# A GNN kernel on one core: ACT's third high part between the copies, GpSimd's third low part ahead of its sum of the first layer's state, and the first items in another order

## The chip, the core and the metric

The kernel runs on one core of a Trainium2 chip. The core has a matrix engine (TensorE, PE in the profile), a vector engine (VectorE, DVE), a scalar engine (ScalarE, ACT), GpSimd (POOL) and SyncE (SP), which issues all of this kernel's transfers. Each engine works through its own list of instructions in order, and waits between engines are semaphores. The metric is the device time of one execution in microseconds (us).

## What is computed

A layer norm with ReLU, then three layers of a graph network with one GRU cell, for 32 graphs of 512 nodes and 256 features, with the input added at the end:

```python
h = jnp.maximum(_layernorm(x, axis=-1), 0.0)
A = (adj != 0).astype(x.dtype)
for i in range(3):
    m = jnp.einsum('bnd,de->bne', h, weight[i])
    aggr = jnp.einsum('bst,bsd->btd', A, m)
    gi = aggr @ w_ih.T + b_ih
    gh = h @ w_hh.T + b_hh
    r = sigmoid(i_r + h_r); z = sigmoid(i_z + h_z)
    n = tanh(i_n + r * h_n)
    h = (1.0 - z) * n + z * h
return x + h
```

Here `x` is 32 x 512 x 256, `adj` 32 x 512 x 512, `weight` 3 x 256 x 256, `w_ih` and `w_hh` 768 x 256; i_r, i_z, i_n are the thirds of gi, and h_r, h_z, h_n those of gh.

## The kernel before

**Items and pairs.** Graphs go in 16 pairs. An item is one layer of one graph; a pair has six items, q = 0 to 5, in which layer l = q // 2 and graph m = q % 2 alternate, so that a graph's update has the other graph's item to finish in. PE's code for an item is `item` at line 1319. Pairs 1 to 14 are a loop on ACT, DVE and GpSimd; pair 0 and pair 15 are written out.

**Two halves of a number.** Values go to PE as two float16 parts: ACT makes the high part (a copy to float16), GpSimd or DVE the low part (value minus high part), and a product is three matmuls: high by high, low by high, high by low. `nat` and `hT` are the state with nodes or features on the partitions; the transposed state comes by transfers (`DMA_TRANSPOSE`).

**Seven products.** The weights' 2 x 2 blocks are multiplied by Strassen's scheme, in Winograd's form, so that an item needs seven block products and not eight. It takes sums of the state (`th_sb`, four of them) and of the aggregate (`ta_sb`, four: T1, T2, T3, T4), and sums of the weights made once at the start (`form_sb`, `formh_sb`). In PE's order an item is: the aggregation (16 matmuls into `agg_ps`), the products into `a_ps`, `p_ps`, `an_ps`, `pn_ps`, the second block into `b_ps`/`bn_ps` (T2), the **third block** into `b_ps`/`bn_ps` (T3), the products of the fourth into `p_ps`/`pn_ps`, and the **last block** into `b_ps`/`bn_ps` (T4). The third block waits for DVE's shared sum (`u4_ready`, line 1013) and for GpSimd's low part of T3; the last block waits for DVE's corner sum (`c22_ready`, line 1024) and for the low part of T4.

**ACT in an item** (`item`, line 733): gates of the item before, high parts of the aggregate, of the sums T1 and T2, tanh, then the copies of partial results between banks, `copy_m1` (line 658), `copy_m1n` (663), `copy_m5` (668), T4's high part, `copy_m5n` (673), T3's high part (613), then the high part of the renewed state (608).

**DVE in an item**: the sums of the aggregate (926), then the update of the state of the item before: `weigh` (lines 973 and 981) and `renew` (991). In q = 0 and q = 5 the shared sums (1013, 1019) come ahead of `renew`, else `renew` comes first. Then the sums of the state (909, 915, 921), the gates' products (960, 966) and the corner sums (1024, 1029).

**GpSimd in an item** (`item`, line 542): low parts of T1, of two sums of the state (494), of T2; in q = 0 the sum of the first layer's state of graph 1 (`sum_h0`, line 470), in q = 5 that of the next pair's graph 0; low part of T3 (482), low part of the state (476, behind ACT's high part and so behind `renew`), low part of T4 (482), low part of the other two sums (488), and in the last layer the low part of the next pair's normalised input (518).

**The start.** The products of `weight` and `w_ih` are made by PE, copied and scaled by ACT and DVE (lines 817 to 830, 1250), cut into high and low parts (ACT 785, 790, 796, 801; DVE 1149, 1155, 1162, 1168) and added up to forms (DVE 1175; high parts ACT 806, 811; low parts GpSimd 500, 506). `first_item` of each engine interleaves that work with the first item (pair 0, q = 0).

## Time and profile before

| | us |
|---|---|
| median of 3 runs (1778.17 to 1779.9) | 1779.72 |
| the profiled execution | 1774.96 |
| its span, first to last instruction | 1773.2 |

The profile is of one execution. The page has the busy time of each engine; the waits view says for which engine an engine stood idle; the timeline lists instructions in order with their start and length in us. Two numbers in square brackets behind an instruction are the idle time of its engine ahead of it and what ended it. PE's full clock is granted in 99.3% of the span.

### The profile page before, as it was taken

Reading aid. Unit: us, or ns where it says so; the run is one execution under the profiler, and the core shown is the slowest. Engines: PE = TensorE matmul, PEld = TensorE weight load, DVE = VectorE, ACT = ScalarE, POOL = GpSimd, SP = SyncE. Lnnn points to the kernel's source line nnn. Section 1 sums busy time; section 2 is a strip of 40 time slices with the busy share of each in tenths; the row PEclk is TensorE's granted clock in tenths of the full one; section 3 lists DMA queues with packets and bytes.
Section 4 is the critical chain, followed back from the end, with each engine's and each line's share of the span. In section 5 each row is a group of like instructions: output and inputs, shape, how many; then the busy total and the mean of one; then the engine's idle time right before and its main releaser. Section 6 shows DMA issues by size and latency. Waiting matters only on the chain.

```text
span 1773.2 us, 37306 instructions
## 1 busy us (share of the span) xinstructions
PE 1692.4 (95%) x13739; PEld 1346.5 (76%) x13739; DVE 1543.8 (87%) x2801; ACT 1275.1 (72%) x2502; POOL 1049.5 (59%) x820
## 2 busy tenths in 40 slices
PE   8889999999999999999999999999999999999997
PEld 5667877777777787777878777777777868777775
DVE  7798988889888898988889898888988889888877
ACT  5767776777768676776777768676777777868675
POOL 4557566475755657566475655656566475664643
PEclk8999999999999999999999999999999999999998
DMA  4324343433333433343433333433433343433231
GB/s 149 84 66 85 89 90 90 102 90 95 60 96 96 96 84 73 106 90 90 96 96 87 69 96 96 96 84 66 113 80 100 84 99 76 87 91 74 46 79 48
DMA packets 337870, 154.80 MB, mean 87 GB/s; under 512 B 270672, under 2 KB 321104, under 8 KB 337744
## 3 DMA queue, kind: packets, MB, share of 16 engines
q1 hardware_dynamic: 337744, 152.88, 36.5%
q8 instruction: 109, 1.79, 0.4%
q14 instruction: 17, 0.14, 0.0%
HBM read 69.47 MB, written 16.78 MB: 49 GB/s over the span
## 4 chain that ended last, share of the span: by engine, by line
PE 62%; POOL 12%; DVE 11%; ACT 7%; issue 5%; DMA 2%; SPq 0%; DVEq 0%; ACTq 0%; POOLq 0%
PE agg_ps L1353 7%; PE agg_ps L1355 7%; PE b_ps L1306 5%; PE b_ps L1309 5%; PE b_ps L1308 5%; POOL ta_lo L482 4%; PE a_ps L1306 3%; PE a_ps L1309 3%; PE a_ps L1308 3%; PE p_ps L1306 3%; PE p_ps L1308 3%; PE p_ps L1309 3%; POOL nat_lo L518 3%; POOL prod_sb L470 2%; PE bn_ps L1306 2%
## 5 line engine op out<-in xcount | busy, mean ns | idle before, releaser
L482 POOL TENSOR_TENSOR ta_lo<-ta_sb,ta_hi 128x256 f16<-128x256 f32 x384 | 327.0, 852 | 297.4 <-ACT ta_hi L613 295.4
L1353 PE MATMUL agg_ps<-mask,nat_hi 128*128 128x512 f16 x768 | 291.1, 379 | 2.8 <-DMA nat_lo<-hT_lo 2.8
L1355 PE MATMUL agg_ps<-mask,nat_lo 128*128 128x512 f16 x768 | 291.1, 379 | 0.0
L488 POOL TENSOR_TENSOR th_lo<-th_sb,th_hi 128x512 f16<-128x512 f32 x96 | 119.8, 1248 | 261.1 <-ACT th_hi L618 261.1
L476 POOL TENSOR_TENSOR hT_lo<-hT,hT_hi 128x1024 f16<-128x1024 f32 x95 | 202.5, 2132 | 110.5 <-ACT hT_hi L608 110.5
L1306 PE MATMUL b_ps<-th_hi,wh_hi 128*128 128x256 f16 x576 | 157.2, 273 | 47.3 <-POOL ta_lo L482 44.2
L608 ACT ACTIVATE hT_hi<-hT 128x1024 f16<-128x1024 f32 x95 | 100.5, 1058 | 119.8 <-DVE hT L991 119.8
L926 DVE SCALAR_TENSOR_TENSOR ta_sb<-agg_ps,c_sb 128x256 f32<-128x256 f32 x192 | 80.4, 419 | 107.6 <-ACT agg_hi L646 105.8
L637 ACT ACTIVATE n_sb<-n_sb,bih_sb,gate_unscale 128x512 f32<-128x512 f32 (+1 forms) x193 | 155.8, 808 | 21.3 <-DVE n_sb L966 21.0
L627 ACT ACTIVATE r_sb<-stage,bsum,gate_unscale 128x256 f32<-128x256 f32 x96 | 57.4, 598 | 154.6 <-DVE stage L1024 154.6
L613 ACT ACTIVATE ta_hi<-ta_sb 128x256 f16<-128x256 f32 x384 | 159.8, 416 | 6.6 <-DVE ta_sb L926 5.9
L981 DVE TENSOR_TENSOR r_sb<-z_sb,r_sb 128x1024 f32<-128x1024 f32 x95 | 149.0, 1569 | 12.7
L1309 PE MATMUL b_ps<-th_hi,wh_lo 128*128 128x256 f16 x576 | 157.3, 273 | 0.0
L1308 PE MATMUL b_ps<-th_lo,wh_hi 128*128 128x256 f16 x576 | 157.2, 273 | 0.0
L1306 PE MATMUL b_ps<-ta_hi,wx_hi 128*128 128x256 f16 x576 | 157.2, 273 | 0.0
L1308 PE MATMUL b_ps<-ta_lo,wx_hi 128*128 128x256 f16 x576 | 157.0, 273 | 0.0
L1309 PE MATMUL b_ps<-ta_hi,wx_lo 128*128 128x256 f16 x576 | 157.0, 273 | 0.0
L1353 PEld LDWEIGHTS agg_ps<-mask,nat_hi 128*128 128x128 f16 x768 | 75.1, 98 | 84.4 <-DMA nat_lo<-hT_lo 3.9
L1355 PEld LDWEIGHTS agg_ps<-mask,nat_lo 128*128 128x128 f16 x768 | 75.1, 98 | 80.6 <-issue 0.2
L991 DVE SCALAR_TENSOR_TENSOR hT<-n_sb,r_sb 128x1024 f32<-128x1024 f32 x95 | 120.3, 1267 | 3.4
L1306 PE MATMUL a_ps<-agg_hi,wx_hi 128*128 128x256 f16 x384 | 105.0, 273 | 10.2 <-DVE agg_lo L953 7.0
L494 POOL TENSOR_TENSOR th_lo<-th_sb,th_hi 128x512 f16<-128x512 f32 x96 | 111.4, 1160 | 0.0
(237 smaller groups left out, 6106.8 us busy)
## 6 DMA issues: line engine op xcount, KB each, us to landing
adj_in<-adj SPq DMA_DIRECT2D x32, 1024.0 KB, 7.8
x_in<-x SPq DMA_DIRECT2D x32, 512.0 KB, 4.1
x_out<-x SPq DMA_DIRECT2D x32, 512.0 KB, 4.8
out<-x_out SPq DMA_DIRECT2D x31, 512.0 KB, 3.2
nat_hi<-hT_hi SPq DMA_TRANSPOSE x64, 3.1
nat_lo<-hT_lo SPq DMA_TRANSPOSE x64, 3.1
stage<-w_t SPq DMA_DIRECT2D x3, 256.0 KB, 5.7
stage<-wih_t SPq DMA_DIRECT2D x2, 384.0 KB, 4.1
```

What stands on the lines that cost most here:

```text
L476: pool.tensor_tensor(hT_lo[m][(l + 1) % 2][:, :, :], hT[m][:, :, :], hT_hi[m][(l + 1) % 2][:, :, :], ALU.subtract).then_inc(h_lo_ready, 1)
L482: pool.tensor_tensor(ta_lo[:, k, :], ta_sb[:, k, :], ta_hi[:, k, :], ALU.subtract).then_inc(ta_lo_ready[k], 1)
L488: pool.tensor_tensor(th_lo[:, 0:2, :], th_sb[:, 0:2, :], th_hi[:, 0:2, :], ALU.subtract).then_inc(th13_lo_ready, 1)
L613: act.activation(ta_hi[:, k, :], ta_sb[:, k, :], ACT.Copy).then_inc(ta_hi_ready[k], 1)
L637: act.activation(n_sb[:, j, part], pre_sb[:, j, part], ACT.Tanh, bias=bih_sb[:, 2 * DC + j:2 * DC + j + 1], scale=gate_unscale[:, 0:1]).th ...
L981: dve.tensor_tensor(dif_sb[:, :, :], z_sb[:, :, :], dif_sb[:, :, :], ALU.mult).then_inc(zdif_ready, 1)
L991: dve.scalar_tensor_tensor(out=hT[m][:, :, :], in0=n_sb[:, :, :], scalar=H_SCALE, in1=dif_sb[:, :, :], op0=ALU.mult, op1=ALU.subtract).the ...
L1306: pe.matmul(dst[:, s, :], w_hi[:, g, :], x_hi, start=start and s == slots[0], stop=False, skip_group_check=True)
L1308: pe.matmul(dst[:, s, :], w_hi[:, g, :], x_lo, start=False, stop=False, skip_group_check=True)
L1309: last = pe.matmul(dst[:, s, :], w_lo[:, g, :], x_hi, start=False, stop=True, skip_group_check=True)
L1353: pe.matmul(agg_ps[:, j, :], nat_hi[m][:, j, c, :], mask[m][:, c, :], start=c == 0, stop=False)
L1355: mm = pe.matmul(agg_ps[:, j, :], nat_lo[m][:, j, c, :], mask[m][:, c, :], start=False, stop=c == SC - 1)
```

## The change

It changes the order of instructions, not what they compute; in the loop it moves two things:

- ACT makes the high part of T3 between `copy_m1` and `copy_m1n`, not behind `copy_m5n`.
- GpSimd makes the low part of T3 ahead of `sum_h0` in q = 0 and q = 5, not behind it.

In the start and the first items: the high and low parts of the products' two diagonal halves are made one at a time, and PE waits for the first one alone ahead of its first products and for the second later; DVE takes the second graph's statistics ahead of the scaling of the first product, and GpSimd its power (`rstd`) right behind the first graph's low part; GpSimd and ACT take the second graph's normalised input earlier in the first item (ahead of the third form); ACT makes the last raw high parts behind the third form's; the scaling of the second layer's product and its high parts move behind the first item's gates.

```diff
--- before.py
+++ after.py
@@ -526,15 +526,16 @@
 
             def first_item():
                 ta_low(0, 0, T1)
+                formh_low(1)
                 th24_low(0, 0)
+                form_low(1)
                 ta_low(0, 0, T2)
-                rstd(0, 1)
                 formh_low(2)
                 form_low(2)
                 ta_low(0, 0, T3)
+                ln_lo(0, 1)
                 formh_low(3)
                 form_low(3)
-                ln_lo(0, 1)
                 ta_low(0, 0, T4)
                 sum_h0(0, 1, True)
                 th13_low(0, 1)
@@ -546,11 +547,11 @@
                 ta_low(p, q, T2)
                 if first and q % 2 == 0:
                     forms_low(l, 2)
+                ta_low(p, q, T3)
                 if q == 0:
                     sum_h0(p, 1)
                 if q == ITEMS - 1 and not last:
                     sum_h0(p + 1, 0)
-                ta_low(p, q, T3)
                 state_lo(*before(p, q))
                 ta_low(p, q, T4)
                 if q < ITEMS - 1 or not last:
@@ -573,12 +574,11 @@
             rstd(0, 0)
             pool.wait_ge(scales_ready, 4)
             ln_lo(0, 0)
+            rstd(0, 1)
             formh_low(0)
             sum_h0(0, 0, True)
             form_low(0)
-            formh_low(1)
             th13_low(0, 0)
-            form_low(1)
             first_item()
             pair(0, first=True)
             with pool.Fori(1, PAIRS - 1) as p:
@@ -679,10 +679,6 @@
                 act.wait_ge(rz12_ready, items(p, q))
                 z_gate(p_ps, 0, 1)
                 r_gate(p_ps, 0, 1)
-                if weights:
-                    act.wait_ge(wx_scaled, 2)
-                    raw_high_top(weights)
-                    raw_high_last(weights)
                 if forms:
                     act.wait_ge(form_ready, FORMS * (forms + 1))
                     act.activation(wx_hi[:, forms, 3:3 + FORMS, :, :], form_sb[:, :, :, :],
@@ -690,6 +686,11 @@
                 if weights:
                     z_gate(c22_sb, 1, 1)
                     z_gate(a_ps, 0, 0)
+                    act.activation(prod_sb[:, 1, :, :], prod_sb[:, 1, :, :], ACT.Copy,
+                                   scale=wx_scale[:, 0:1]).then_inc(wx_scaled, 1)
+                    act.wait_ge(wx_scaled, 2)
+                    raw_high_top(weights)
+                    raw_high_last(weights)
                 if not last:
                     act.wait_ge(u3_ready, items(p, q))
                     act.wait_ge(u3n_ready, items(p, q))
@@ -703,28 +704,29 @@
 
             def first_item():
                 agg_high_first(0, 0)
+                formh_high(1)
+                raw_high(0, 1)
                 th13_high(0, 0)
                 agg_high_second(0, 0)
+                ta_high(0, 0, T1)
+                form_high(1)
+                ln_center(0, 1)
                 th24_high(0, 0)
-                ta_high(0, 0, T1)
                 ta_high(0, 0, T2)
                 act.wait_ge(b_covered, 2)
                 copy_m1(0, 0)
                 copy_m1n(0, 0)
+                ln_hi(0, 1)
                 formh_high(2)
                 form_high(2)
+                ta_high(0, 0, T3)
+                copy_m5(0, 0)
+                copy_m5n(0, 0)
+                formh_high(3)
+                form_high(3)
                 rawh_high_last()
                 raw_high_last(0)
-                copy_m5(0, 0)
-                copy_m5n(0, 0)
-                ta_high(0, 0, T3)
-                ln_center(0, 1)
-                formh_high(3)
-                form_high(3)
                 ta_high(0, 0, T4)
-                ln_hi(0, 1)
-                act.activation(prod_sb[:, 1, :, :], prod_sb[:, 1, :, :], ACT.Copy,
-                               scale=wx_scale[:, 0:1]).then_inc(wx_scaled, 1)
                 act.wait_ge(biases_ready, 2)
                 act.wait_ge(rz11_ready, 1)
                 r_gate(a_ps, 0, 0)
@@ -747,11 +749,11 @@
                 z_gate(b_ps, 1, 0)
                 act.wait_ge(z_sig[1][0], items(*ended))
                 copy_m1(p, q)
+                ta_high(p, q, T3)
                 copy_m1n(p, q)
                 copy_m5(p, q)
                 ta_high(p, q, T4)
                 copy_m5n(p, q)
-                ta_high(p, q, T3)
                 if l == LAYERS - 1 and not last:
                     ln_hi(p + 1, m)
                 state_hi(*ended, first)
@@ -779,22 +781,25 @@
                 for q in range(1 if first else 0, ITEMS):
                     item(p, q, first, last)
 
+            def raw_high(l, d):
+
+                act.activation(wx_hi[:, l, d, :, :], raw_top(prod_sb[:, l, :, :], d),
+                               ACT.Copy).then_inc(raw_hi_ready, 1)
+
             def raw_high_top(l):
 
                 for d in range(DC):
-                    act.activation(wx_hi[:, l, d, :, :], raw_top(prod_sb[:, l, :, :], d),
-                                   ACT.Copy).then_inc(raw_hi_ready, 1)
+                    raw_high(l, d)
 
             def raw_high_last(l):
 
                 act.activation(wx_hi[:, l, 2, :, :], raw(prod_sb[:, l, :, :], 1, 1),
                                ACT.Copy).then_inc(raw_hi_ready, 1)
 
-            def rawh_high_top():
-
-                for d in range(DC):
-                    act.activation(wh_hi[:, d, :, :], raw_top(whh_sb[:, :, :], d),
-                                   ACT.Copy).then_inc(rawh_hi_ready, 1)
+            def rawh_high(d):
+
+                act.activation(wh_hi[:, d, :, :], raw_top(whh_sb[:, :, :], d),
+                               ACT.Copy).then_inc(rawh_hi_ready, 1)
 
             def rawh_high_last():
 
@@ -830,17 +835,16 @@
             act.activation(whh_sb[:, :, :], whh_sb[:, :, :], ACT.Copy,
                            scale=wh_scale[:, 0:1]).then_inc(wh_scaled, 1)
             act.wait_ge(wh_scaled, 1)
-            rawh_high_top()
-            formh_high(0)
+            rawh_high(0)
             for n in range(8, 10):
                 copy_product(n)
+            formh_high(0)
             act.wait_ge(wx_scaled, 1)
-            raw_high_top(0)
+            raw_high(0, 0)
             form_high(0)
-            formh_high(1)
             for n in range(10, WPRODS):
                 copy_product(n)
-            form_high(1)
+            rawh_high(1)
             first_item()
             pair(0, first=True)
             with act.Fori(1, PAIRS - 1) as p:
@@ -1029,16 +1033,13 @@
                 dve.tensor_tensor(c22n_sb[:, :, :], bn_ps[:, :, :], m5n_sb, ALU.add).then_inc(c22n_ready, 1)
 
             def first_item():
-                first_statistics(1)
-                first_mean(1)
-                for k in (2, 3):
-                    make_formh(k)
-                    if k == 2:
-                        dve.wait_ge(prod_ready, WPRODS)
-                    make_form(0, k)
+                make_formh(2)
+                dve.wait_ge(prod_ready, WPRODS)
+                make_form(0, 2)
+                make_formh(3)
+                make_form(0, 3)
                 rawh_low_last()
                 raw_low_last(0)
-                ln_offset(0, 1)
                 shared_sum(0, 0)
                 shared_sum_n(0, 0)
                 dve.wait_ge(adj_loaded[1], 16)
@@ -1142,12 +1143,16 @@
                 for q in range(1 if first else 0, ITEMS):
                     item(p, q, first, last)
 
+            def raw_low(l, d):
+
+                dve.wait_ge(raw_hi_ready, 3 * l + d + 1)
+                dve.tensor_tensor(wx_lo[:, l, d, :, :], raw_top(prod_sb[:, l, :, :], d), wx_hi[:, l, d, :, :],
+                                  ALU.subtract).then_inc(raw_lo_ready, 1)
+
             def raw_low_top(l):
 
                 for d in range(DC):
-                    dve.wait_ge(raw_hi_ready, 3 * l + d + 1)
-                    dve.tensor_tensor(wx_lo[:, l, d, :, :], raw_top(prod_sb[:, l, :, :], d), wx_hi[:, l, d, :, :],
-                                      ALU.subtract).then_inc(raw_lo_ready, 1)
+                    raw_low(l, d)
 
             def raw_low_last(l):
 
@@ -1155,12 +1160,11 @@
                 dve.tensor_tensor(wx_lo[:, l, 2, :, :], raw(prod_sb[:, l, :, :], 1, 1), wx_hi[:, l, 2, :, :],
                                   ALU.subtract).then_inc(raw_lo_ready, 1)
 
-            def rawh_low_top():
-
-                for d in range(DC):
-                    dve.wait_ge(rawh_hi_ready, d + 1)
-                    dve.tensor_tensor(wh_lo[:, d, :, :], raw_top(whh_sb[:, :, :], d), wh_hi[:, d, :, :],
-                                      ALU.subtract).then_inc(rawh_lo_ready, 1)
+            def rawh_low(d):
+
+                dve.wait_ge(rawh_hi_ready, d + 1)
+                dve.tensor_tensor(wh_lo[:, d, :, :], raw_top(whh_sb[:, :, :], d), wh_hi[:, d, :, :],
+                                  ALU.subtract).then_inc(rawh_lo_ready, 1)
 
             def rawh_low_last():
 
@@ -1245,6 +1249,8 @@
             dve.tensor_scalar(gate_scale[:, :], rpow2[:, :], W_SCALE, None, ALU.mult).then_inc(scales_ready, 1)
             dve.tensor_scalar(gate_unscale[:, :], pow2[:, :], 1.0 / W_SCALE, None, ALU.mult).then_inc(scales_ready, 1)
 
+            first_statistics(1)
+            first_mean(1)
             dve.wait_ge(prod_copied, PER_LAYER)
             dve.wait_ge(scales_ready, 4)
             dve.tensor_scalar(prod_sb[:, 0, :, :], prod_sb[:, 0, :, :], wx_scale[:, 0:1], None,
@@ -1253,20 +1259,23 @@
             make_formh(0)
             dve.wait_ge(wx_scaled, 1)
             make_form(0, 0)
+            rawh_low(0)
+            ln_offset(0, 1)
+            raw_low(0, 0)
             make_formh(1)
+            ta1_sum(0, 0)
+            low_agg(0, 0, 0)
+            th13_sum(0, 0, True)
             dve.wait_ge(prod_ready, 2 * PER_LAYER)
             make_form(0, 1)
-            rawh_low_top()
-            ta1_sum(0, 0)
-            low_agg(0, 0, 0)
-            raw_low_top(0)
-            th13_sum(0, 0, True)
+            rawh_low(1)
             ta2_sum(0, 0)
             low_agg(0, 0, 1)
             th2_sum(0, 0, True)
             th4_sum(0, 0, True)
+            ta3_sum(0, 0)
             ta4_sum(0, 0)
-            ta3_sum(0, 0)
+            raw_low(0, 1)
             dve.wait_ge(b_loaded, 32)
             dve.tensor_tensor(bsum[:, :], bih_sb[:, :], bhh_sb[:, :], ALU.add).then_inc(biases_ready, 1)
             dve.tensor_scalar(bhn[:, :], bhh_sb[:, 2 * DC:3 * DC], gate_scale[:, 0:1], None,
@@ -1362,11 +1371,11 @@
                     pe.wait_ge(prod_copied, WPRODS)
                     cover(b_ps)
                     cover(bn_ps)
-                    pe.wait_ge(rawh_lo_ready, 2)
+                    pe.wait_ge(rawh_lo_ready, 1)
                     rz(a_ps, wh_hi, wh_lo, A11, *h11, begin=True)
                     cand_h(an_ps, A11, *h11, begin=True)
                     pe.wait_ge(agg_lo_ready, 1)
-                    pe.wait_ge(raw_lo_ready, 2)
+                    pe.wait_ge(raw_lo_ready, 1)
                     rz(a_ps, wxh, wxl, A11, *a11).then_inc(m1_ready, 1)
                     cand_a(an_ps, A11, *a11).then_inc(m1n_ready, 1)
                     pe.wait_ge(th13_lo_ready, 1)
@@ -1378,6 +1387,7 @@
                     rz(p_ps, wxh, wxl, S1, *ta[T1]).then_inc(m5_ready, 1)
                     cand_a(pn_ps, S1, *ta[T1]).then_inc(m5n_ready, 1)
                     pe.wait_ge(m1_copied, 1)
+                    pe.wait_ge(rawh_lo_ready, 2)
                     rz(a_ps, wh_hi, wh_lo, A12, *h21)
                     pe.wait_ge(th24_lo_ready, 1)
                     pe.wait_ge(formh_lo_ready, 2)
@@ -1416,6 +1426,8 @@
                 cand_h(bn_ps, S2, *th[T2]).then_inc(u2n_ready, 1)
                 cand_h(an_ps, A12, *h21)
                 pe.wait_ge(agg_lo_ready, halves(p, q, 1))
+                if start:
+                    pe.wait_ge(raw_lo_ready, 2)
                 cand_a(an_ps, A12, *a21).then_inc(n11_ready, 1)
                 rz(a_ps, wxh, wxl, A12, *a21).then_inc(rz11_ready, 1)
 
```

## Rows read from the trace of the kernel before

**Rows 1.** The page, part 1: busy us (share) x instructions, by engine.
```profile
PE 1692.4 (95%) x13739; PEld 1346.5 (76%) x13739; DVE 1543.8 (87%) x2801; ACT 1275.1 (72%) x2502; POOL 1049.5 (59%) x820
```

**Rows 2.** The waits: who waited for whom, total us, times, longest.
```profile
PE b_ps L1306 <- POOL ta_lo L482: 44.2, 31, 1.8
...
ACT bn_ps L663 <- PE an_ps L1309: 57.0, 95, 1.9
```

**Rows 3.** Timeline of PE: start, length, line, operands [idle before, what ended it].
```profile
897.63 0.27 PE L1306 MATMUL b_ps<-th_hi,wh_hi 128*128 128x256 f16 x1 [1.76 <-POOL ta_lo L482]
...
901.56 0.27 PE L1306 MATMUL b_ps<-th_hi,wh_hi 128*128 128x256 f16 x1
...
920.09 0.27 PE L1306 MATMUL b_ps<-th_hi,wh_hi 128*128 128x256 f16 x1 [1.15 <-POOL ta_lo L482]
...
922.05 0.38 PE L1353 MATMUL agg_ps<-mask,nat_hi 128*128 128x512 f16 x1
...
939.25 0.38 PE L1353 MATMUL agg_ps<-mask,nat_hi 128*128 128x512 f16 x1
...
950.57 0.27 PE L1306 MATMUL b_ps<-th_hi,wh_hi 128*128 128x256 f16 x1
...
971.71 0.27 PE L1306 MATMUL b_ps<-th_hi,wh_hi 128*128 128x256 f16 x1
```

**Rows 4.** Timeline of GpSimd in the last item of pair 7.
```profile
892.77 3.10 POOL L470 TENSOR_TENSOR prod_sb<-hT_hi,hT_lo 128x1024 f32<-128x1024 f16 x1
...
895.84 1.65 POOL L482 TENSOR_TENSOR ta_lo<-ta_sb,ta_hi 128x256 f16<-128x256 f32 x1
...
900.22 0.67 POOL L482 TENSOR_TENSOR ta_lo<-ta_sb,ta_hi 128x256 f16<-128x256 f32 x1
```

**Rows 5.** Timeline of DVE in the same item.
```profile
892.41 1.48 DVE L981 TENSOR_TENSOR r_sb<-z_sb,r_sb 128x1024 f32<-128x1024 f32 x1
...
895.48 1.48 DVE L991 SCALAR_TENSOR_TENSOR hT<-n_sb,r_sb 128x1024 f32<-128x1024 f32 x1
```

**Rows 6.** Timeline of ACT, DVE, GpSimd, second to fourth item of pair 8.
```profile
928.05 0.58 ACT L658 ACTIVATE b_ps<-a_ps 128x512 f32<-128x512 f32 x1 [0.29 <-PE a_ps L1309]
...
929.28 1.23 DVE L981 TENSOR_TENSOR r_sb<-z_sb,r_sb 128x1024 f32<-128x1024 f32 x1
...
945.55 1.65 POOL L482 TENSOR_TENSOR ta_lo<-ta_sb,ta_hi 128x256 f16<-128x256 f32 x1
...
946.80 1.48 DVE L981 TENSOR_TENSOR r_sb<-z_sb,r_sb 128x1024 f32<-128x1024 f32 x1
...
948.31 1.23 DVE L991 SCALAR_TENSOR_TENSOR hT<-n_sb,r_sb 128x1024 f32<-128x1024 f32 x1
...
949.45 0.69 DVE L1013 TENSOR_TENSOR p_ps<-b_ps,stage 128x512 f32<-128x512 f32 x1
...
970.85 0.68 DVE L1024 TENSOR_TENSOR stage<-b_ps,stage 128x512 f32<-128x512 f32 x1
```

**Rows 7.** Timeline, first item of pair 8 (DVE) and of pair 2 (DVE, PE).
```profile
910.76 2.93 DVE L981 TENSOR_TENSOR r_sb<-z_sb,r_sb 128x1024 f32<-128x1024 f32 x1
...
270.50 1.23 DVE L981 TENSOR_TENSOR r_sb<-z_sb,r_sb 128x1024 f32<-128x1024 f32 x1
...
279.63 0.27 PE L1306 MATMUL b_ps<-th_hi,wh_hi 128*128 128x256 f16 x1 [0.96 <-POOL ta_lo L482]
```

**Rows 8.** Timeline of the start: DVE, ACT, GpSimd, PE.
```profile
43.14 0.70 DVE L1013 TENSOR_TENSOR p_ps<-b_ps,stage 128x512 f32<-128x512 f32 x1
...
47.32 1.56 ACT L726 ACTIVATE prod_sb<-prod_sb,wx_scale 128x1536 f32<-128x1536 f32 x1
...
47.57 2.13 POOL L518 TENSOR_TENSOR nat_lo<-ln_y,nat_hi 128x1024 f16<-128x1024 f32 x1
...
53.03 2.13 POOL L470 TENSOR_TENSOR hT<-hT_hi,hT_lo 128x1024 f32<-128x1024 f16 x1 [2.71 <-DMA hT_lo<-nat_lo]
...
62.25 0.28 PE L1306 MATMUL a_ps<-agg_hi,wx_hi 128*128 128x256 f16 x1 [3.08 <-DVE agg_lo L953]
```

## The prediction

> **What bounds the kernel now.** I read the page first: PE is busy for 95% of the span, DVE for 87%, GpSimd (POOL) for 59% [rows 1]. PE is the bound, so the question is only where PE stands still, and the waits of PE answer it: the largest by far is 44.2 us in 31 waits on GpSimd's low parts of the sums [rows 2]. So I read the timeline of PE through one pair in the middle of the run (pair 8, with the last item of pair 7 ahead of it). An item without a wait is 17.20 us, from 922.05 to 939.25. The two items with waits are the last of a pair, which stops 1.76 us ahead of its third block (897.63), and the first, which stops 1.15 us ahead of its last block (920.09) [rows 3]. Fifteen pairs of such items, and one more, are the 31 waits.
>
> The two waits are not for the same part. In the last item the order of GpSimd is: second low part, sum of the first layer's state (892.77), third low part (895.84, ends 897.49, and PE starts 0.14 later), low part of the state, fourth low part (900.22) [rows 4]. PE waits for the third. In the first item, PE's last block needs the fourth, which stands behind the low part of the state; the change moves neither.
>
> **A lock between DVE and GpSimd.** An instruction of DVE with two operands in SBUF and one of GpSimd don't run side by side. Line 991 begins at 895.48 while GpSimd's sum runs to 895.87, and takes 1.48 us [rows 4, 5]; where nothing stands against it, it takes 1.23 [rows 6]. So it really began at 895.73, 0.14 before the end of the other. The third low part (0.67 us alone, as the fourth) took 1.65 us behind it, from 896.82, again 0.14 before line 991's end. The sum took 3.10 us: 0.98 waiting for line 981, then 2.12. Which comes first decides. Line 981 of the first item took 2.93 us against 1.23 us in pair 2, where GpSimd's sum came later [rows 7].
> The Trainium skill ("SBUF — State Buffer", section "Who interferes with whom") says the same of a DVE instruction with two SBUF inputs and a GpSimd one that reads SBUF, but has the loser blocked for the whole instruction; by that each meeting below would cost 0.14 us more, some 0.4 us a pair and 5 us in all. The rows have the earlier handover, and they decide. Its rule speaks against this change: a low part moved forward lands in DVE's update of the state.
>
> **The last item of a pair.** ACT now makes the third high part right after the first copy, so that GpSimd has it when it has done the second. GpSimd's second low part ends at 892.81, line 981 has been waiting since 892.41 and goes first until 893.89; the third low part follows, 893.75 to 894.42. PE's third block then starts without a wait, at 895.87 or sooner. But the sum now runs from 894.38 to 896.50, over the start of line 991 at 895.48, which gets its turn at 896.36 and ends at 897.59, not 896.96: 0.63 later. Behind it hang, one after the other, ACT's high part of the state, GpSimd's low part of it, and the fourth low part, so this ends at 901.52, not 900.89, and PE's last block starts at 901.66 where it started at 901.56 [rows 3 to 5]. The wait of 1.8 us moves from the third block to the last, and the item is **0.10 us longer**. If the meeting with line 991 did not happen, line 991 would end at 896.71, the fourth low part at 900.64, and the item would be 0.78 us shorter: the other end.
>
> **The first item.** The sum behind the third low part lands after line 981, as in pair 2, where PE's wait is 0.96 and not 1.15 us [rows 7]: **0.19 us shorter**. The fourth low part keeps the rest.
>
> **The items between.** The moved high part fits in the gap in which ACT waits for PE ahead of its second copy, 57.0 us over 95 items, 0.6 us each [rows 2], so ACT's copies cost nothing; that gap is the cover, and without it the copies would come some 0.3 us later. But the low part moves from behind DVE's update of the state into it. In the second item the first copy ends at 928.63, the high part some 0.3 later, and the low part runs from about 929.02 to 929.69 and line 981, due at 929.28, starts at 929.55: DVE is 0.27 us late [rows 6]. In the third item the second low part (945.55) already makes line 981 take 1.48 us; the third low part now comes right behind line 981 (which ends at 948.55, 0.27 late), from 948.41 to 949.08, where line 991, due at 948.31 + 0.27, waits for it until 948.94: 0.36 us more, 0.63 in sum. Line 1013, which PE's third block needs, then ends at 949.45 + 0.69 + 0.63 = 950.77, and PE wants it at 950.57: about 0.25 us of waiting. In the fourth item the meeting with line 981 adds 0.27, 0.90 in sum, and line 1024 ends at 970.85 + 0.68 + 0.90 = 972.43; PE's last block stood at 971.71, so it starts **0.8 us** later over these three items together [rows 3, 6]. Does the lateness carry from item to item? DVE has little idle time in these items, and its own order is a queue; I take it that it does, up to the fifth item, where ACT's wait for PE makes an end of it. Bounds: 0 (absorbed) to 1.1 us (the longer hold of the lock).
>
> The sum over a pair is 0.10 - 0.19 + 0.8, about +0.7 us. Not every pair need be alike, since a late transfer now and then lengthens an item and gives DVE time; I count 12 of the 14 full pairs: **+8.6 us**.
>
> **The first items.** The change spreads ACT's high parts and DVE's low parts so that PE's first products need one part, not two. What it brings must be read at the last wait of the start, 3.08 us ahead of 62.25, in the second item [rows 8]; the earlier waits only move the start of an item that then waits there. That wait hangs on the second graph's state sum at 53.03, this on a transfer, this on the low part of the second graph's normalised input at 47.57, which now stands straight behind the third low part. I put the sum at about 46.4, 6.6 us sooner. Two things give part of it back. ACT's scaling of the second layer's product (1.56 us at 47.32), which lay in a time when nobody waited for ACT, comes behind the gates, ahead of the three high parts and the high part of the sums that the second item needs: 1.6 us. And DVE's shared sum (43.14) stands behind two low parts whose high parts ACT now makes after its third form, with GpSimd's long low part on the lock just then: I put it at 45.3, later, so PE's third block of the first item starts later, not sooner; of that about 1 us reaches the end. Sum: **-4 us**, with 0 and -6.6 as ends.
>
> **The time.** The profiled execution took 1774.96 us (its span 1773.2), the median of the runs is 1779.72, 4.8 higher. 1774.96 + 8.6 - 4 = 1779.6 for a like profiled execution; on the median 1779.72 + 4.6, about **1784**.
>
> **Rivals.**
> - *Lateness is absorbed.* The second to fourth items stay at 17.20: only -0.09 us a pair is left, -1.3 in fourteen pairs, -4 at the start: 1774. For it: line 1013 in the third item ends 0.43 us before PE wants it, a small error in my 0.63 removes the first wait. Against it: three meetings add up.
> - *The sum stays clear of line 991.* -0.78 us in each of 15 last items, -11.7, and -0.19 in the first ones, -2.8; with the start 1761. Nothing in the items between, too, as in the case above. It would need GpSimd's sum to begin before line 981. The rows have line 981 waiting since 892.41, ahead of it.
> - *The wait goes and nothing is late next.* All 44.2 us and the start: 1731.5. It would need the fourth low part to come free of the state's low part; nothing in the change does that.
> - *Slower, by one mechanism:* the lateness of DVE in the second to fourth items is my forecast already; with the start bringing nothing it is 1788, and if each hand-over costs 0.14 more, 1793. It decides from where line 1013 of the third item ends after 950.57.
> - *The start brings more* (-6.6) *with the loops as forecast:* 1781.7.
>
> **How the numbers follow.** A measurement can tell 0.2%, 3.6 us. The forecast (+8.6, -4) 0.40, its own range 1780 to 1790; the start bringing more 0.12; the start bringing nothing, or more at the lock, 0.10; absorbed 0.20; sum clear of line 991 0.13; all gone 0.05. Of the forecast's 0.40, 0.30 lies above 1783.3 and 0.10 within 0.2%; the 0.12 falls within; the 0.10 is slower; of absorbed, 0.12 is faster and 0.08 within; the last two are faster, 0.18. So faster 0.30, within 0.30, slower 0.40. The range leaves out the case of all gone and most of that of 1761 below, and a little above: 1765 to 1792.
>
> **What would show it.** Right: the 1.8 us wait of a last item stands ahead of its last block and the third block has none; line 991 there takes about 2.1 us; the first item's wait is 0.96; line 981 of the second item takes 1.5 us; third and fourth items are longer than 17.20, by some 0.3 and 0.5; the second item's wait at the start comes about 4 us sooner. Wrong: last items shorter than 19.3 us (the chain behind the update is not what I think), items two to four at 17.20 (absorbed), the second copy of ACT late, or a start that is not shorter.

## The result: 1781.93 us, 0.2% above before, where 1784 was forecast

| | before | after |
|---|---|---|
| median (range) of 15 runs each, same chip | 1778.17 us (1774.27 to 1780.87) | 1781.93 us (1779.63 to 1783.88) |
| ratio, 95% interval | | 1.002 (1.0012 to 1.0028) |
| the profiled execution | 1774.96 | 1782.46 |
| its span | 1773.2 | 1780.6 |
| pair 1 starts at (PE's first aggregation matmul) | 155.73 | 152.16 |
| pairs 1 to 14 | 1496.8 | 1507.1 |
| pair 15 | 120.6 | 121.3 |

The change costs 0.2%. In the profiled executions the start is 3.6 us shorter, and the pairs are 11.0 us longer. An item's length, here and below, is the distance between the first aggregation matmuls of two items in PE's timeline.

### The profile page after: what moved, and what is told of

The parts are those of the page before. It is cut to its first block, busy times and chain, and to the rows that moved or that the text cites. A ratio compares the mean times of both kernels' runs of the same rounds, so it can differ in the third digit from the quotient of the medians.

```text
span 1780.6 us, 37307 instructions
## 1 busy us (share of the span) xinstructions
PE 1696.5 (95%) x13739; PEld 1338.2 (75%) x13739; DVE 1547.0 (87%) x2801; ACT 1274.6 (72%) x2502; POOL 1030.7 (58%) x820
## 4 chain that ended last, share of the span: by engine, by line
PE 31%; DVE 29%; issue 16%; POOL 14%; ACT 8%; DMA 2%; DVEq 0%; SPq 0%; ACTq 0%; POOLq 0%
PE agg_ps L1362 5%; PE agg_ps L1364 5%; POOL hT_lo L476 4%; POOL ta_lo L482 4%; DVE r_sb L985 4%; DVE r_sb L977 3%; DVE n_sb L964 3%; PE b_ps L1315 2%; POOL nat_lo L518 2%; DVE ta_sb L930 2%; DVE n_sb L970 2%; PE b_ps L1318 2%; PE b_ps L1317 2%; DVE pn_ps L1023 2%; ACT r_sb L627 2%
## 5 line engine op out<-in xcount | busy, mean ns | idle before, releaser
L482 POOL TENSOR_TENSOR ta_lo<-ta_sb,ta_hi 128x256 f16<-128x256 f32 x384 | 311.1, 812 | 158.1 <-ACT ta_hi L613 157.4
L488 POOL TENSOR_TENSOR th_lo<-th_sb,th_hi 128x512 f16<-128x512 f32 x96 | 118.3, 1233 | 260.2 <-ACT th_hi L618 260.2
L1315 PE MATMUL b_ps<-th_hi,wh_hi 128*128 128x256 f16 x576 | 157.7, 274 | 51.7 <-POOL ta_lo L482 42.3
L985 DVE TENSOR_TENSOR r_sb<-z_sb,r_sb 128x1024 f32<-128x1024 f32 x95 | 143.1, 1506 | 12.7
L995 DVE SCALAR_TENSOR_TENSOR hT<-n_sb,r_sb 128x1024 f32<-128x1024 f32 x95 | 131.8, 1388 | 3.4
L1315 PEld LDWEIGHTS b_ps<-th_hi,wh_hi 128*128 128x128 f16 x576 | 56.1, 97 | 77.8 <-DVE stage L1028 54.8
```

The lines of the kernel that those rows point to most:

```text
L482: pool.tensor_tensor(ta_lo[:, k, :], ta_sb[:, k, :], ta_hi[:, k, :], ALU.subtract).then_inc(ta_lo_ready[k], 1)
L488: pool.tensor_tensor(th_lo[:, 0:2, :], th_sb[:, 0:2, :], th_hi[:, 0:2, :], ALU.subtract).then_inc(th13_lo_ready, 1)
L985: dve.tensor_tensor(dif_sb[:, :, :], z_sb[:, :, :], dif_sb[:, :, :], ALU.mult).then_inc(zdif_ready, 1)
L995: dve.scalar_tensor_tensor(out=hT[m][:, :, :], in0=n_sb[:, :, :], scalar=H_SCALE, in1=dif_sb[:, :, :], op0=ALU.mult, op1=ALU.subtract).the ...
L1315: pe.matmul(dst[:, s, :], w_hi[:, g, :], x_hi, start=start and s == slots[0], stop=False, skip_group_check=True)
```

## The profile after

The page, part 1, which answers to [rows 1]:

```profile
PE 1696.5 (95%) x13739; PEld 1338.2 (75%) x13739; DVE 1547.0 (87%) x2801; ACT 1274.6 (72%) x2502; POOL 1030.7 (58%) x820
```

The waits of PE (who waited for whom, total us, times, longest), for [rows 2]:

```profile
PE b_ps L1315 <- POOL ta_lo L482: 42.3, 31, 1.9
PE a_ps L1315 <- DVE agg_lo L957: 9.1, 12, 1.6
PE agg_ps L1362 <- DMA nat_lo<-hT_lo: 5.4, 7, 1.3
```

Still 31 waits for GpSimd's low parts, 42.3 us where there were 44.2. The second line has 12 waits for DVE's `agg_lo`, 9.1 us, where before there were 6 of 7.0 us in all; the third has 7 waits for the transfer that turns the low part of the state, 5.4 us, where before there were 4 of 2.8 us.

PE's timeline, last item of pair 7 and pair 8, for [rows 3]. Lines 1315 and 1362 are the former 1306 and 1353:

```profile
885.03 0.38 PE L1362 MATMUL agg_ps<-mask,nat_hi 128*128 128x512 f16 x1
...
902.37 0.27 PE L1315 MATMUL b_ps<-th_hi,wh_hi 128*128 128x256 f16 x1 [1.85 <-POOL ta_lo L482]
...
904.33 0.38 PE L1362 MATMUL agg_ps<-mask,nat_hi 128*128 128x512 f16 x1
...
920.70 0.27 PE L1315 MATMUL b_ps<-th_hi,wh_hi 128*128 128x256 f16 x1 [0.96 <-POOL ta_lo L482]
...
922.66 0.38 PE L1362 MATMUL agg_ps<-mask,nat_hi 128*128 128x512 f16 x1
...
939.87 0.38 PE L1362 MATMUL agg_ps<-mask,nat_hi 128*128 128x512 f16 x1
...
951.45 0.28 PE L1315 MATMUL b_ps<-th_hi,wh_hi 128*128 128x256 f16 x1
...
957.36 0.38 PE L1362 MATMUL agg_ps<-mask,nat_hi 128*128 128x512 f16 x1
...
973.07 0.28 PE L1315 MATMUL b_ps<-th_hi,wh_hi 128*128 128x256 f16 x1
...
975.04 0.38 PE L1362 MATMUL agg_ps<-mask,nat_hi 128*128 128x512 f16 x1
```

The last item's wait now stands 1.96 us ahead of its end, at the last block, and no longer at the third. The first item's wait is 0.96. The third item is 957.36 - 939.87 = 17.49 us long and the fourth 17.68, where both were 17.21. All three are as forecast.

GpSimd and DVE in the last item of pair 7, for [rows 4] and [rows 5] (985 and 995 are the former 981 and 991):

```profile
891.88 3.26 POOL L482 TENSOR_TENSOR ta_lo<-ta_sb,ta_hi 128x256 f16<-128x256 f32 x2
895.11 2.12 POOL L470 TENSOR_TENSOR prod_sb<-hT_hi,hT_lo 128x1024 f32<-128x1024 f16 x1
899.47 2.12 POOL L476 TENSOR_TENSOR hT_lo<-hT,hT_hi 128x1024 f16<-128x1024 f32 x1 [2.25 <-ACT hT_hi L608]
901.55 0.67 POOL L482 TENSOR_TENSOR ta_lo<-ta_sb,ta_hi 128x256 f16<-128x256 f32 x1
```

```profile
893.13 1.48 DVE L985 TENSOR_TENSOR r_sb<-z_sb,r_sb 128x1024 f32<-128x1024 f32 x1
...
896.20 2.11 DVE L995 SCALAR_TENSOR_TENSOR hT<-n_sb,r_sb 128x1024 f32<-128x1024 f32 x1
```

The second and third low parts (x2) end at 895.14, and the sum follows until 897.23, over the start of line 995. Line 995 waits for it, takes 2.11 us and ends at 898.31; ACT's high part, GpSimd's low part of the state and the fourth low part hang behind it one after the other, to 902.22, and PE starts 0.15 later.

DVE in the second to fourth items of pair 8, for [rows 6] (1017 and 1028 are the former 1013 and 1024):

```profile
929.90 1.50 DVE L985 TENSOR_TENSOR r_sb<-z_sb,r_sb 128x1024 f32<-128x1024 f32 x1
...
947.69 1.48 DVE L985 TENSOR_TENSOR r_sb<-z_sb,r_sb 128x1024 f32<-128x1024 f32 x1
949.21 1.57 DVE L995 SCALAR_TENSOR_TENSOR hT<-n_sb,r_sb 128x1024 f32<-128x1024 f32 x1
950.70 0.69 DVE L1017 TENSOR_TENSOR p_ps<-b_ps,stage 128x512 f32<-128x512 f32 x1
...
972.33 0.68 DVE L1028 TENSOR_TENSOR stage<-b_ps,stage 128x512 f32<-128x512 f32 x1
```

Line 1017 ends at 951.39, and PE's third block starts at 951.45. That is 11.58 us into the item, where before it was 11.32 (950.57 - 939.25): 0.26 us later. Line 1028 ends at 973.01 and the last block of the fourth item starts at 973.07. From the start of the second item this is 50.41 us, and before it was 49.66 (971.71 - 922.05): 0.75 us later, where the forecast had 0.8.

The start, for [rows 8], from the timelines of DVE, PE, GpSimd and ACT:

```profile
44.45 0.68 DVE L1017 TENSOR_TENSOR p_ps<-b_ps,stage 128x512 f32<-128x512 f32 x1
...
45.19 0.39 PE L1315 MATMUL b_ps<-th_hi,wh_hi 128*128 128x256 f16 x1 [5.41 <-DVE p_ps L1017]
...
46.12 2.86 POOL L470 TENSOR_TENSOR hT<-hT_hi,hT_lo 128x1024 f32<-128x1024 f16 x1 [0.20 <-DMA hT_lo<-nat_lo]
...
53.28 1.57 ACT L689 ACTIVATE prod_sb<-prod_sb,wx_scale 128x1536 f32<-128x1536 f32 x1
...
60.25 0.28 PE L1315 MATMUL a_ps<-agg_hi,wx_hi 128*128 128x256 f16 x1 [0.98 <-DVE agg_lo L957]
```

The second graph's state sum starts at 46.12 (53.03 before) and the wait of 3.08 is 0.98. It is paid for ahead of it: PE stands 5.41 us until 45.19 for the shared sum, which starts at 44.45.

Where the 10.3 us of pairs 1 to 14 are, by item (sums over 14 pairs, us):

| | first | second | third | fourth | fifth | last |
|---|---|---|---|---|---|---|
| before | 259.0 | 242.5 | 241.3 | 241.0 | 242.1 | 271.0 |
| after | 256.6 | 242.0 | 249.4 | 248.1 | 241.8 | 269.2 |
| difference | -2.4 | -0.5 | +8.1 | +7.1 | -0.3 | -1.8 |

## The experiments

Each ran beside the kernel before on the same chip. All but the first are edits of the changed kernel. Ratios are to before, with the 95% interval; before itself has medians from 1776.5 to 1782.2 us on the chips used, so times of two experiments are best compared by their ratios.

### Which half costs: the loop alone and the start alone

e1_loop_only is before with only the two moved calls of `item`; e2_start_only is after with these two taken back:

```diff
-                ta_low(p, q, T3)        # GpSimd, ahead of the sums
                 if q == 0:
                     sum_h0(p, 1)
...
+                ta_low(p, q, T3)
...
-                ta_high(p, q, T3)       # ACT, behind copy_m1
                 copy_m1n(p, q)
                 copy_m5(p, q)
                 ta_high(p, q, T4)
                 copy_m5n(p, q)
+                ta_high(p, q, T3)
```

> The loop's two moves alone, with the start of the kernel before. Theory (the loop costs, the start gives): pairs 1 to 15 took 1617.5 us before and 1628.5 in the changed kernel, the start was 3.6 us shorter; so this one is 3.6 us above the changed kernel, about 1785.5, and above the one before by 0.4%. Rival (the parts are of the same sign, the whole 3.8 us comes from the start): as the kernel before, 1778.

> The new start with the loop of the kernel before. Theory: 3.6 us below the kernel before, about 1774.6, pair 1 starts at about 152.2 us, and its pairs are like those before (waits of 1.76 and 1.15 us). Rival (what the start gives is lost again behind it): 1778.

The loop alone: 1785.98 us, 1.0049 (1.0032 to 1.0066), with 1507.0 us for pairs 1 to 14. The start alone: 1770.11 us, 0.9966 (0.9953 to 0.9978), pair 1 at 151.09 and the pairs as before (1495.9 us). So the loop costs some 9 us and the start gives some 6 us: the near nothing of the whole is two effects of opposite sign.

### Where the loop costs: the middle items

e3_middle_as_before keeps the early high part in the first and last item alone:

```diff
-                ta_high(p, q, T3)
+                if q in (0, ITEMS - 1):
+                    ta_high(p, q, T3)
                 copy_m1n(p, q)
...
+                if q not in (0, ITEMS - 1):
+                    ta_high(p, q, T3)
```

> The changed kernel, but ACT makes the third high part late again in items q = 1 to 4, and early in q = 0 and 5 alone. Theory (the third low part blocks DVE's update there, and the lateness adds up): third and fourth items come back from 17.5 to 18.0 and 17.7 to 17.2 us, 15 us less in all, about 1767. Rival (those items are longer for ACT's copies or for late transfers): the fourth item stays at 17.7, within 3 us of 1782.

1766.77 us, 0.9949 (0.9933 to 0.9966). The third and fourth items are back at 17.21 us, pairs 1 to 14 take 1493.7. So the cost was in the middle items, and the high part moved into them was its cause. The last item is 19.47 here, where it is 19.30 in the changed kernel; more on that below.

### Each half of the moved step alone

e5_high_only takes back GpSimd's order, e6_low_only takes back ACT's (the two hunks of the diff above, one each).

> The changed kernel with GpSimd's order in the loop as before (sum of the first layer's state ahead of the third low part), so that of the loop's two moves ACT's alone is left. Theory: the items between keep their cost (the high part decides when GpSimd's low part meets DVE there), and last and first items are as before, 19.4 with the wait ahead of the third block and 18.5: 15 us above the start alone, about 1785. Rival (ACT's move costs nothing by itself, the cost comes from GpSimd's order): as the start alone, 1770.

> The changed kernel with ACT's order in the loop as before (third high part last), so that GpSimd's move alone is left. Theory: the items between are as before, 17.2. In a first item the sum now waits for the late high part and runs over the start of the renewal of the state, which is some 1 us late: 19.4 us for 18.5; last items about 19.5. So 1770 + 15, about 1785 again. Rival (GpSimd's move alone takes the wait away): below 1765.

High part alone: 1781.83 us, 1.0004 (0.998 to 1.0028), by the ratios 0.4% or 7 us above the start alone, where 15 us were expected; between the two profiled spans it is 12 us (1780.0 and 1768.1). The wait of the last item is back at the third block, and the third and fourth items are 17.49 and 17.69 all the same. GpSimd's order has no part in their cost. The last item is 19.22 us and not the 19.4 of the theory.

Low part alone: 1808.67 us, 1.0168 (1.0133 to 1.0202), 23 us over what I expected. The waits are as thought, 2.0 us in first and last items. What I had not thought of is what PE does after them. Two first items of this kernel, pairs 6 and 8, in PE's timeline, and PE's busy time and granted clock (the 1.00 and the 0.50) in a stretch behind each wait:

```profile
721.62 0.27 PE L1315 MATMUL b_ps<-th_hi,wh_hi 128*128 128x256 f16 x1 [2.00 <-POOL ta_lo L482]
...
722.41 0.42 PE L1318 MATMUL b_ps<-th_hi,wh_lo 128*128 128x256 f16 x1
...
940.62 0.27 PE L1315 MATMUL b_ps<-th_hi,wh_hi 128*128 128x256 f16 x1 [2.00 <-POOL ta_lo L482]
...
941.16 0.27 PE L1318 MATMUL b_ps<-th_hi,wh_lo 128*128 128x256 f16 x1
```

```profile
705.00:721.00 16.00, 14.62 (x122) 1.00 0.19 36
722.00:725.10 3.10, 3.10 (x17) 0.50 0.95 198
...
940.70:942.50 1.80, 1.80 (x18) 1.00 0.83 154
```

Behind the first of these waits PE's clock is granted at half (1.2 GHz), a matmul takes 0.42 us and not 0.27, and the item is 20.97 us long; behind the second, just as long, nothing falls and the item is 19.37. Of 14 first items 10 are over 20.6 us. That is 18 us of the span over the 14 waits themselves, by the mean first item of 20.67 less 19.37. Four of the 14 last items have half clock behind their wait too, and are 19.96 to 20.75 us, where the others are 19.6. The profiled execution, at 1818.2 us, is the slowest of the four, so the median one loses less to this. In the changed kernel the two waits are 1.85 and 0.96 us, and its first items are 18.33 in all 14 pairs.

### What PE waits for in the last item

e7_small_sum leaves out most of the sum of the first layer's state in the last item (4 of 512 columns of each part are summed), so it leaves out most of the next pair's state and serves for the waits alone:

```diff
+                pool.tensor_tensor(state(m, 0, False)[:, :, 0:4], hT_hi[m][0][:, :, 0:4],
+                                   hT_lo[m][0][:, :, 0:4], ALU.add).then_inc(h0_summed, 1)
```

e4_t4_first makes the fourth low part ahead of the low part of the state in first and last items:

```diff
+                if q in (0, ITEMS - 1):
+                    ta_low(p, q, T4)
                 state_lo(*before(p, q))
-                ta_low(p, q, T4)
+                if q not in (0, ITEMS - 1):
+                    ta_low(p, q, T4)
```

> The changed kernel, but the sum of the first layer's state in a last item covers 4 columns of 512, so it holds GpSimd for a moment only; the first layer's state of graph 0 of pairs 1 to 15 is left out but for those, and the time is read for the waits alone. Theory (the long sum holds back line 995, the renewal of the state, and so the fourth low part): line 995 there from 2.1 to 1.2 us, last items from 19.3 to about 18.5, 12 us less, 1770. Rival (the renewal is late for another reason): last items at 19.3, 1782.

> The changed kernel, but GpSimd makes the fourth low part ahead of the state's low part in items q = 0 and 5. Theory (PE's last block waits for nothing but that low part, DVE's corner sum being next, 0.8 us sooner): first items 18.33 to about 17.5, last items 19.3 to 18.5, 24 us less, about 1758. Rival (DVE's corner sum is as late as the low part, because both hang on the update): the same wait with DVE's line 1028 as its end, less than 5 us gained.

Without the sum: 1772.96 us (1765.8 to 1778.2), 0.9956 (0.9924 to 0.9988). The renewal of the state (DVE) and PE's wait in the last item of pair 8:

```profile
999.35 1.21 DVE L1002 SCALAR_TENSOR_TENSOR hT<-n_sb,r_sb 128x1024 f32<-128x1024 f32 x1
...
1004.64 0.27 PE L1322 MATMUL b_ps<-th_hi,wh_hi 128*128 128x256 f16 x1 [0.96 <-POOL ta_lo L489]
```

2.11 us are now 1.21, and 1.85 us of wait are 0.96: what DVE loses to the sum arrives at PE in full, through the low part of the state. The item is 18.42 long.

With the fourth low part first: 1760.45 us, 0.9907 (0.9891 to 0.9924), first items 17.71 and last items 18.52. The same item (DVE, GpSimd, PE):

```profile
994.62 2.10 DVE L998 SCALAR_TENSOR_TENSOR hT<-n_sb,r_sb 128x1024 f32<-128x1024 f32 x1
...
995.60 1.65 POOL L482 TENSOR_TENSOR ta_lo<-ta_sb,ta_hi 128x256 f16<-128x256 f32 x1
...
999.98 0.28 PE L1318 MATMUL b_ps<-th_hi,wh_hi 128*128 128x256 f16 x1 [1.03 <-DVE stage L1031]
```

The low part is done at 997.25, and PE waits, for DVE's corner sum now, 1.03 us. This shows that the order low part of the state, fourth low part was what held PE, and that DVE is next.

### Both repairs, and one step on

e11_middle_and_t4 has the edits of e3 and e4 together. e9_gate_first is that kernel, and in first and last items ACT makes its first reset gate ahead of the state's high part; e13_gate_last_item does so in the last item alone.

```diff
-                state_hi(*ended, first)
+                if q in (0, ITEMS - 1):
+                    act.wait_ge(h_new, items(*ended))
+                else:
+                    state_hi(*ended, first)
                 act.wait_ge(rz11_ready, items(p, q))
                 r_gate(a_ps, 0, 0)
+                if q in (0, ITEMS - 1):
+                    state_hi(*ended, first)
```

> Both cures together: ACT's third high part late in items q = 1 to 4, early in q = 0 and 5, and GpSimd's fourth low part ahead of the state's low part in q = 0 and 5. Theory (two separate costs that add): 15 us and 21 us less than the changed kernel, about 1746. Rival (they share a cause): about 1758, as the second alone.

> As both cures together, and in items q = 0 and 5 ACT makes its first gate ahead of the high part of the state, behind the same wait for the renewal. Theory (PE's last block there now waits for DVE's corner sum, which hangs on that gate): the corner sum 1 us sooner, first items 17.2, last items about 17.7, 20 us less, about 1727. Rival (the state's low part, 1 us later, runs over DVE's sums with the lock and makes DVE late into the next item): part of it comes back as waits ahead of the aggregate's products, about 1740.

> This is the kernel with the middle items as before and GpSimd's fourth low part first in the first and last item of a pair, plus one more edit, in the last item alone: ACT makes its first reset gate of the next item ahead of the high part of the state. With that edit in both items the time did not fall (1748.10 beside 1748.93): last items 18.67 -> 18.00 and first items 17.70 -> 17.33, but second to fourth items 17.21 -> 17.38, 17.84, 17.45, since DVE entered the first and the second item 0.58 us later than without it (its first ta_sb after 3.34 us of the item and not 2.76). Theory (DVE has time to give only where PE waits): with the edit in the last item alone DVE enters the first item 0.58 us late, the wait of 0.33 us there takes up about that much, and the second item gets 0.25 us or less; last items 18.00, first items 17.7, second to fourth some 0.3 in sum over 17.21. A pair is 0.3 to 0.4 us shorter than without the edit: about 1743. Rival (the lateness comes back in full wherever it is put): the second to fourth items grow by 0.67 in sum, 1748 to 1749. Second rival: the first item is so late that it grows to over 18, and the time is over 1750.

Both repairs: 1748.93 us, 0.9844 (0.9828 to 0.986), the middle items 17.21, the first 17.70, the last 18.67. The two costs add. The largest wait of PE is now on DVE:

```profile
PE b_ps L1321 <- DVE stage L1034: 19.6, 30, 1.0
```

With the gate first in both items: 1748.10 us, 0.9837 (0.982 to 0.9853), not the 1727 of the theory. The last item is 18.00 and the first 17.33, and the second to fourth are 17.38, 17.84 and 17.45. The start of the first item of pair 8 (PE) and DVE's first work on its aggregate, in e11 and then in e9:

```profile
888.66 0.38 PE L1368 MATMUL agg_ps<-mask,nat_hi 128*128 128x512 f16 x1
...
891.42 0.42 DVE L936 SCALAR_TENSOR_TENSOR ta_sb<-agg_ps,c_sb 128x256 f32<-128x256 f32 x1 [0.41 <-ACT agg_hi L649]
```

```profile
889.36 0.38 PE L1373 MATMUL agg_ps<-mask,nat_hi 128*128 128x512 f16 x1
...
892.70 0.42 DVE L941 SCALAR_TENSOR_TENSOR ta_sb<-agg_ps,c_sb 128x256 f32<-128x256 f32 x1 [0.70 <-ACT agg_hi L649]
...
935.99 0.28 PE L1326 MATMUL b_ps<-th_hi,wh_hi 128*128 128x256 f16 x1 [0.45 <-DVE p_ps L1028]
```

DVE comes to the first item 2.76 us after its start in e11 and 3.34 in e9, 0.58 late, and is as late in the second (3.33 and 2.76); PE waits for it in the third, 0.45 us.

With the gate first in the last item alone: 1749.77 us, 0.9803 (0.9773 to 0.9834; before was 1782.17 beside it). The last item is 18.00 again, and the first has grown from 17.70 to 18.00, where the theory had it unchanged; of 14 pairs 6 have a third item of 17.70. Over 14 pairs first and last items give 5.4 us and third and fourth take back 7.3; pairs 1 to 14 take 1477.7 us, beside 1475.7 in e11.

It looks as if the rival held, but what comes back is not DVE's lateness. DVE comes to the first item after 3.33 us and to the second after 2.75, as in e11, so the lateness ends in the first item, as the theory had it. Pairs 4, 5, 10 and 14, whose third and fourth items are 17.21, are 0.4 us shorter than in e11 (104.83 to 104.85 us), which is the theory's number. What the others take back stands at the end of the second item, here in pair 9 (DVE, GpSimd, and PE's wait in the third item):

```profile
1029.65 1.39 DVE L981 TENSOR_TENSOR n_sb<-c22n_sb,n_sb 128x256 f32<-128x256 f32 x1
...
1029.61 1.16 POOL L488 TENSOR_TENSOR th_lo<-th_sb,th_hi 128x512 f16<-128x512 f32 x1 [2.97 <-ACT th_hi L621]
...
1035.50 0.28 PE L1326 MATMUL a_ps<-agg_hi,wx_hi 128*128 128x256 f16 x1 [0.32 <-DVE agg_lo L968]
```

GpSimd has the lock 0.04 us ahead of a DVE instruction of 0.42 us, which then takes 1.39. This is so in the six pairs with a third item of 17.70 and at a like place of two others, and in no pair of e11; "A tie at the lock" below is about it. By the ratios e13 may be a little the faster of the two, but their intervals meet at 0.983, and the profiled executions don't show it.

### The start

e8_shared_sum_first has DVE make the last two raw low parts behind the shared sums and not ahead of them (their high parts stand behind the last of ACT's four forms), so that PE's wait of 5.41 us goes:

```diff
-                rawh_low_last()
-                raw_low_last(0)
...
+                rawh_low_last()
+                raw_low_last(0)
```

> The changed kernel, but in the first item DVE makes the two shared sums ahead of the two last low parts of the weights, not behind them. Theory (the 5.4 us wait of PE at 45.2 us is DVE's queue, held by parts whose high parts come late and by the lock): PE's third block of the first item 4 us sooner, then a wait of about 1 us for the fourth form's low part, pair 1 sooner by about 3 us, 1779. Rival (the second item hangs on ACT's scaling and the second graph's sum, so the gain is lost there): pair 1 starts within 1 us of 152.2, 1782.

1787.54 us (three runs from 1787.3 to 1788.0, one at 1775.24), 1.0024 (0.9988 to 1.0061); by the ratio this can't be told from the changed kernel. The wait of 5.41 is gone, one of 2.38 us for the fourth form's low part comes behind it, the second item starts at 50.12 and not 53.84, and then PE stands 0.63, 2.14 and 0.79 us in it, where after has one wait of 0.98; pair 1 starts at 151.84, beside 152.16. So the rival (nothing gained) is the nearer one, as the prediction had it: the earlier wait only moves the start of an item that then waits. In the profiled execution the pairs are 6 us longer than in after, though this edit touches no instruction of the loop; the next section has what differs in them.

### A tie at the lock

In 6 of the 14 pairs the third item is 17.98 us, not 17.49. DVE and GpSimd at the end of the second item, in pair 8 and in pair 11, and what PE waits for in the third item of pair 11:

```profile
939.77 0.42 DVE L970 TENSOR_TENSOR n_sb<-c22n_sb,n_sb 128x256 f32<-128x256 f32 x1
...
939.73 1.48 POOL L488 TENSOR_TENSOR th_lo<-th_sb,th_hi 128x512 f16<-128x512 f32 x1 [2.98 <-ACT th_hi L618]
...
1262.46 1.40 DVE L970 TENSOR_TENSOR n_sb<-c22n_sb,n_sb 128x256 f32<-128x256 f32 x1
...
1262.42 1.16 POOL L488 TENSOR_TENSOR th_lo<-th_sb,th_hi 128x512 f16<-128x512 f32 x1 [2.97 <-ACT th_hi L618]
...
1268.31 0.28 PE L1315 MATMUL a_ps<-agg_hi,wx_hi 128*128 128x256 f16 x1 [0.49 <-DVE agg_lo L957]
```

Both ask within 0.04 us of each other. In pair 8 DVE goes first and GpSimd takes 1.48 us, where in pair 11 it takes 1.16; in pair 11 it is GpSimd, and DVE takes 1.40 where it takes 0.42, which costs PE 0.49 us. Before had this in 1 pair of 14; e1 has it in 2 and e8 in 4, and e8 has another in the fourth item, 18.55 us in 7 pairs. e12_no_tie makes line 970 earlier, ahead of half of the output's sum, so that another instruction of DVE stands at that point:

```diff
+                pre_n(p, q, 1, 1, c22n_sb)
...
-                pre_n(p, q, 1, 1, c22n_sb)
```

> The changed kernel with one swap on DVE in items q = 1 and 2: the second sum of a candidate's gate (line 970) ahead of the first half of the output's sum, not behind it. In the changed kernel line 970 and GpSimd's low part (line 488) ask for the lock within 0.05 us of one another; where GpSimd wins, the next item is 0.5 to 0.9 us longer. Theory: with the swap DVE always comes first there, no third item of 17.98 and no fourth of 18.55 is left, about 1778. Rival (the long items come from something else): they stay, 1782.

1779.86 us, 1.0015 (1.0005 to 1.0024). No third item is 17.98 any more (0 of 14) and no fourth 18.55, so the tie is the cause of those items. What it is worth in the whole stays open: pairs 1 to 14 take 1505.6 us beside 1507.1, and the ratios, 1.0015 and 1.002, can't be told apart.

## Why the prediction was right, and what in it was off

**The lock.** The size of a meeting was read right. Line 995 of the last item ends at 898.31, and alone it takes 1.23 us, so by that its work began at 897.08, 0.15 us ahead of the end of GpSimd's sum at 897.23: the earlier handover, as in the rows of before.

**The last item: +0.10 forecast, -0.08 measured** (19.38 to 19.30). The wait moved where it was said to, line 995 takes 2.11 us, and PE starts 0.15 us behind the fourth low part. The size is off because DVE comes to the item earlier. In before PE waits 0.08 us for DVE's `agg_lo` in this item, in after it does not, and line 991 (995) begins 11.33 us into the item before and 11.17 after. The prediction had taken the start of the step from before. e3, where the middle items are as before, has the wait for `agg_lo` again (0.07 us), the renewal 11.32 us into the item, and 19.47 us for the item, the forecast to 0.01: the 0.17 us comes from the other part of the same change. Over 14 pairs the term is -1.8 us, where the sum, over 12 pairs, had +1.2.

**The first item: -0.19 forecast and measured.** 18.52 to 18.33.

**The middle items: +0.8 forecast.** In pairs without a tie they are 0.28 + 0.48 = +0.76, by the steps that were named: line 985 of the second item at 1.50 us (forecast 1.5), line 995 of the third item at 1.57 (1.23 + 0.36), line 1017 ending 11.52 us into the item (forecast 950.77 - 939.25 = 11.52). e5 and e3 show from two sides that this is the high part's doing. Over 14 pairs the second to fifth items give +14.4 us and not 9.6. The third item is longer in all 14 pairs, the fourth in 12 (in pairs 1 and 6 it stays at 17.22). Six ties make 2.9 of the 4.8 between, and two long items as much: the third of pair 6 with 18.92 and the fourth of pair 11 with 19.11, against 17.49 and 17.69. In both PE waits ahead of the next item's aggregation for the transfer that turns the low part of the state:

```profile
743.46 0.39 PE L1362 MATMUL agg_ps<-mask,nat_hi 128*128 128x512 f16 x1 [1.28 <-DMA nat_lo<-hT_lo]
```

Of the 56 such transfers of pairs 1 to 14 in the loop most land 3.07 us after their issue, in both kernels. These two took 4.65 and 4.84. Before, in the same two items, it was the high part's transfer that took so long (4.70 and 4.74 us), which is issued 2.2 us ahead of the low part's, and PE waited for neither. The renewal of the state, and with it the issue, is 0.6 us later in the changed kernel (14.23 us into the item and not 13.60), so other transfers are the slow ones. e1, e5 and e12, which have the early high part in the middle items, have both long items too, and e2 and e3 have neither. Why some transfers are slow, no run shows. Two slow low parts of before (17.98 in pair 1, 18.35 in pair 12) are in after as well (18.32, 18.03), and one (17.98 in pair 10) is gone, in e3 too, which takes some of it back. The prediction did not foresee the ties, though the trace of before has one such item (17.60 in pair 9).

**The start: -4 forecast, -3.6 in this profile, some -6 by the timed runs of e2.** In the profiles of the eleven kernels that have this start unaltered, pair 1 begins between 149.23 (e13) and 152.32 us (e5), beside 155.73 before (some of them differ in pair 0's later items), so one profile fixes the term to no better than 3 us. That the last wait of the start decides held (e8). The second graph's state sum came at 46.12, forecast at 46.4. The shared sum was at 43.14 by its start and forecast at 45.3; it came at 44.45, so it is 0.85 off, and only its end, 45.13, is near that number. What the forecast did not weigh is PE's clock. PE's windows in before (the first two) and after (the granted clock is the 0.50, 0.57 and 0.66, behind POOL's busy time):

```profile
33.00:42.00 9.00, 7.51 (x35) 5.07 (x36) 8.80 (x22) 5.30 (x12) 7.22 (x8) 0.50 0.00 1
...
62.00:66.00 4.00, 3.75 (x19) 2.73 (x20) 3.87 (x7) 2.05 (x4) 1.96 (x3) 0.57 0.00 0
```

```profile
42.00:52.00 10.00, 6.81 (x38) 5.04 (x39) 8.02 (x11) 2.61 (x5) 6.78 (x5) 0.66 0.77 250
```

Before, PE ran at half clock through 33 to 42 us and again after the 3.08 us wait; after, it does so only around the end of the 5.41 us wait, for 6.8 us (0.66 is the mean of 3.2 us at full and 6.8 us at half clock). Over 23 to 80 us the mean granted clock is 0.88 before and 0.94 after. (The 99.3% given for before is the mean granted clock too, and not the share of the span at full clock.) How many of the 3.6 to 6 us are clock stays open, since no run changed one and not the other.

**The sum.** In the profiled executions: -3.6 at the start, +10.3 in pairs 1 to 14, +0.7 in pair 15, +7.4 in the span where the forecast had +4.6. On the medians it is +3.8, again where the forecast had +4.6. So the misses (last item -3.0, middle items +4.8, start +0.4, pair 15 +0.7) partly cancel, and that the total agrees better than its terms is luck. The 1784 is 2.1 us above the measured 1781.93; 1.6 of that is the median of before, which was 1779.72 over the first three runs and is 1778.17 over fifteen. A small slip of the sum: 12 pairs at +0.71 are 8.5, not 8.6. And +3.8 us is about the 3.6 that the prediction took as the least that a measurement can tell; 15 runs of each tell it.

**The rivals.** Absorbed: no, third and fourth items are longer, and line 1028 ends 0.86 us later than before, counted from the start of the third item. Sum clear of the renewal: no, 2.11 us. All waits gone: no, 31 waits stay; e7 and e4 show what was needed for it, and even then DVE is next. Slower by the lateness: this is the mechanism, at about its forecast size in an item, but the start did bring something. The start brings more: e2's timed runs (-6) say so, its profile (-4.6) only in part.

## What to carry to other kernels

A low part that is moved ahead lands on something: ask for each item of the loop, not only for the one with the wait, which instruction of DVE it now meets. Here the step was wanted in two items of six and cost more than its gain in two of the other four; with the condition `q in (0, ITEMS - 1)` and the fourth low part moved with it, the kernel takes 0.984 of the time of before. When an engine's wait is followed to the end of its chain (third low part, sum, renewal, state's low part, fourth low part), the piece to move is the one that waits for none of the others, not the one whose name stands in the waits view.
